# A decoder layer on eight cores: the hand-over from the last attention unit to the closing stages, rearranged on VectorE and ScalarE

## The chip, the cores and the metric

One Trainium2 chip, all 8 cores, each running the same program on its own slice of the data, with no exchange between them. The metric is the device time in microseconds of the slowest core. Below, PE is TensorE, DVE is VectorE, ACT is ScalarE, POOL is GpSimd, SP is SyncE.

## The reference

A pre-norm decoder layer on x (2 x 2048 x 512), float32, in three residual steps:

```python
x = x + attention(layernorm(x), W_q, W_k, W_v, W_o)   # 16 heads of 32, rotary q and k, softmax over 2048 keys
x = x + gelu(layernorm(x) @ ctx.T) @ ctx              # ctx: 77 x 512, gelu in its tanh form
x = x + clip(layernorm(x) @ sign(W_f).T * scale + bias, -100, 100)
```

## The kernel before

Each core has 512 query rows of one batch entry and all 2048 keys. A first stage (`project`) makes q, k and v. The second (`attend`) is one `Block` in which every engine runs its own instruction list; semaphores tie the lists together. Nothing reorders them: an engine that waits holds back all that stands behind it in its list.

**Units and steps.** The 512 rows are two halves of 256 rows, the 16 heads four chunks of 4 heads; `attend` goes through `NU` = 8 units (a half and a chunk each), of `KT` = 16 key tiles, so `NSTEP` = 128 steps. In step s PE makes scores (L1041), ACT exponentiates them into `pr` (two ACTIVATEs of 512 columns a step, L1153), and PE multiplies values by them (`values`, L1063) into PSUM bank `OV`, columns 0 to 255; columns 256 to 511 collect the row sums of the exponentials. Most row sums are first added up over key tiles in SBUF: POOL adds tiles into `psum_p` (L1281), in the last unit DVE adds tiles 2, 4, 6, 8, 10 and 12 into `psum_d` (`add_tile`, L1193), and PE sends the two sums through a product with `ones` (`row_sums`, L1050). In the last unit tiles 14 and 15 go to PE directly. PE's last group of the last unit, `values(127)`, waits for the last addition into `psum_d` and then for the last into `psum_p`, and only then raises `pv` to `NSTEP`.

**End of a unit.** ACT copies bank `OV` to SBUF (`evacuate`, L1131, `od`), DVE makes the reciprocal of the row sums (`invert`, L1202, `rc`) and multiplies (`multiply`, L1207, `aT`), ACT rounds to float16 (`high`, L1136), POOL makes the remainder (`low`, L1266, `aP`), and PE multiplies by `woT` (`attention_out`, L844). The last unit does this in two parts of 128 rows (t = 0, 1), and nothing of attention runs beside it.

**Closing stages** (`Tail`), per half and per tile t of 128 rows: output product (L844), residual and layer norm (L925 to L937), transposes (L853), copies to float16 pairs (L892, L942), context scores (L862), gelu (L899, L903, L947), context product (L870), residual and norm again, transposes, feed forward (L880), scaling (`scale`, L955), and `finish` (L961 bias, L963 clip, L965 residual), then the store. For half 0 all of this is spread over steps 94 to 125 of attention; on DVE the two `finish` calls of half 0 stand at the end of steps 124 and 125. DVE's `add_tile(s - 2)` puts the addition of key tile 10 in step 124 (ahead of the first `finish`) and that of tile 12 in step 126. For half 1 the stages follow the last unit.

**Idle products.** `keep_busy` (L1092) is a run of 15 matmuls whose result nobody reads. It stands in PE's list before the last unit's output products, before the first transposes and before the second transposes of half 1. PE's list is in order, so the real product behind it waits for all 15.

**Tables.** ACT's function tables are loaded on their own where a function needs them; `gelu(0)` stands inside attention, between exponentials, and `gelu(1)` in the closing stages.

Of the kernel before, what the change touches and what calls it, by code (L numbers as in the profile page):

```python
# [21 lines left out]
F32 = mybir.dt.float32  # L22
F16 = mybir.dt.float16
ALU = mybir.AluOpType
ACT = mybir.ActivationFunctionType
# [3 lines left out]
P = 128  # L29
# [20 lines left out]
QH = NQ // HALVES  # L50
UQ = HC * QH
NU = HALVES * CH
QT = QH // P
NSTEP = NU * KT
# [4 lines left out]
NT = QH // P  # L59
# [25 lines left out]
def adds_done(tiles, s):  # L85
# [10 lines left out]
OV = 3  # L96
# [6 lines left out]
TAIL_AT = {("wo", 0): (94, 98), ("xt", 0): (105, 106), ("ctx", 0): (109, 109), ("co", 0): (112, 113),  # L103
           ("xt", 1): (120, 120), ("ff", 0): (122, 123)}
TAIL_LAG = 1
# [81 lines left out]
def count(kind, u, k=0, t=0):  # L187

    return USE_AT[kind, u, k, t][0] + 1
# [785 lines left out]
def attend(nc, sb, sem, ps, ident, v_all, mxs, stacks, ring, late, out):  # L975


    with ExitStack() as st:
        stacks.ks.append(sb("ks2", [MR + 1, HC, S], F16, st))
        qs, ks = stacks.qs, stacks.ks  # L980
        ones = sb("ones", [P, DK], F32, st)
        psum_p = sb("psum_p", [P, 2, UQ], F32, st)
        psum_d = sb("psum_d", [P, UQ], F32, st)
        pr = sb("pr", [P, NP, 2, UQ // 2], F32, st)
        od = sb("od", [P, 2, 2 * QH], F32, st)
        rc = sb("rc", [P, QH], F32, st)
        aT = sb("aT", [P, CH, NQ], F32, st)
        aP = sb("aP", [P, 2, CH, NQ], F16, st)
        ones_ok, ks2_ones, sc, ex, pv, od_ok = (sem(n, st) for n in ("ones_ok", "ks2_ones", "sc", "ex", "pv", "od_ok"))
# [13 lines left out]
        with nc.Block() as block:  # L1003
# [122 lines left out]
            @block.scalar  # L1126
            def _(act):
                def evacuate(u):
                    act.wait_ge(pv, KT * (u + 1))
                    after(act, on_ok, u - 1)  # L1130
                    act.activation(od[:, u % 2, :], ps[:, OV, :], ACT.Copy).then_inc(od_ok, 1)  # L1131

                def high(u):
                    for n, c, _, q in parts(u):
                        act.wait_ge(on_ok, n + 1)
                        act.activation(aP[:, 0, c, q], aT[:, c, q], ACT.Copy).then_inc(a_hi, 1)  # L1136

                def gelu(f):
                    for t in range(NT):
                        tl.gelu(act, f, t)  # L1140
                        tl.gelu_high(act, f, t)

                for s in range(NSTEP):
                    u, k = s // KT, s % KT
                    for half in range(2):
                        act.wait_ge(sc, 2 * s + half + 1)
                        if half == 0:
                            after(act, pv, s - NP + 1)
                            if s >= NP and (s - NP) % KT in pool_tiles((s - NP) // KT):
                                act.wait_ge(ps_p, adds_done(pool_tiles, s - NP))  # L1150
                            if s >= NP and (s - NP) % KT in dve_tiles((s - NP) // KT):
                                act.wait_ge(ps_d, adds_done(dve_tiles, s - NP))
                        act.activation(pr[:, s % NP, half, :], ps[:, sc_bank(s, half), :], ACT.Exp, scale=SM_SCALE).then_inc(ex, 1)  # L1153
                    if u >= 1 and k == EVACUATE_AT:
                        evacuate(u - 1)
                    if u >= 1 and k == multiply_at(u - 1) + 1:
                        high(u - 1)
                    if s == 24:
                        late.high_context(act)
                    for t in range(NT):  # L1160
                        for n in range(2):
                            if s == TAIL_AT["xt", n][t]:
                                tl.high(act, 0, n, t)
                    if s == TAIL_AT["ctx", 0][-1]:
                        gelu(0)
                evacuate(NU - 1)
                high(NU - 1)
                for t in range(NT):
                    tl.high(act, 1, 0, t)
                gelu(1)  # L1170
                for t in range(NT):
                    tl.high(act, 1, 1, t)

            @block.vector
            def _(dve):
                def add_sums(use):
                    u = use.u
                    sums = od[:, u % 2, QH:2 * QH]
                    dve.wait_ge(od_ok, u + 1)
                    ring.wait_used(dve, use)  # L1180
                    dve.tensor_tensor(sums, ps[:, ring.bank(use), 0:QH], sums, ALU.add).then_inc(ring.freed, 1)

                def add_tile(s):
                    u, k = s // KT, s % KT
                    i = dve_tiles(u).index(k)
                    dve.wait_ge(ex, 2 * s + 2)
                    if i == 1:
                        after(dve, pv, KT * u)
                        first = pr[:, (s - k + dve_tiles(u)[0]) % NP, :, :].rearrange("p a n -> p (a n)")
                    else:  # L1190
                        dve.wait_ge(ps_d, adds_before(dve_tiles, u) + i - 1)
                        first = psum_d[:, :]
                    dve.tensor_tensor(psum_d[:, :], first, pr[:, s % NP, :, :].rearrange("p a n -> p (a n)"), ALU.add).then_inc(ps_d, 1)  # L1193

                def invert(u, t):
                    if u < NU - 1:
                        dve.wait_ge(ring.freed, count("sum", u))
                    else:
                        dve.wait_ge(od_ok, NU)
                    after(dve, on_ok, u)  # L1200
                    q0 = t * P
                    dve.reciprocal(rc[:, q0:q0 + P], od[:, u % 2, QH + q0:QH + q0 + P]).then_inc(rc_ok, 1)  # L1202

                def multiply(u, part):
                    _, c, here, q = part
                    dve.wait_ge(rc_ok, QT * u + here.stop // P)
                    dve.tensor_tensor(aT[:, c, q], od[:, u % 2, here], rc[:, here], ALU.mult).then_inc(on_ok, 1)  # L1207

                def do(use):
                    if use.kind == "mm":  # L1210
                        mxs.reduce(dve, use)
                    elif use.kind == "turn":
                        mxs.negate(dve, use)
                    elif use.kind == "sum":
                        add_sums(use)
                    elif use.kind in ("wo", "co"):
                        tl.residual(dve, use, int(use.kind == "co"))
                    elif use.kind == "xt":
                        tl.low(dve, use)
                    elif use.kind == "ctx":  # L1220
                        tl.gelu_low(dve, use)
                    else:
                        tl.scale(dve, use)

                def tail_of(s):
                    return [use for use in STEP_USES[s] if (use.kind, use.k) in TAIL_AT] if s >= 0 else []

                for s in range(NSTEP):
                    for use in tail_of(s - TAIL_LAG):
                        do(use)  # L1230
                    for use in STEP_USES[s]:
                        if use not in tail_of(s):
                            do(use)
                    u, k = s // KT, s % KT
                    if s >= 2 and (s - 2) % KT in dve_tiles((s - 2) // KT)[1:]:
                        add_tile(s - 2)
                    if u >= 1 and k in invert_at(u - 1):
                        invert(u - 1, invert_at(u - 1).index(k))
                    if u >= 1 and k == multiply_at(u - 1):
                        multiply(u - 1, *parts(u - 1))  # L1240
                    for t in range(NT):
                        for n, stage in enumerate(("wo", "co")):
                            if s == TAIL_AT[stage, 0][t] + TAIL_LAG + STATS_LAG:
                                tl.normalise(dve, 0, n, t)
                        if s == TAIL_AT["ff", 0][t] + TAIL_LAG + 1:
                            tl.finish(dve, 0, t)
                for t, part in enumerate(parts(NU - 1)):
                    invert(NU - 1, t)
                    multiply(NU - 1, part)
                for use in STEP_USES[NSTEP]:  # L1250
                    do(use)
                    if use.kind in ("wo", "co") and use.t == NT - 1:
                        for t in range(NT):
                            tl.normalise(dve, 1, int(use.kind == "co"), t)
                    if use.kind == "ff":
                        tl.finish(dve, 1, use.t)
# [96 lines left out]
```

## Time and profile before

| | us |
|---|---|
| median of 3 runs (lowest, highest) | 415.93 (415.57, 416.64) |
| the profiled execution, its own time | 413.93 |
| its span, slowest core (core 6) | 412.1 |
| spans of the 8 cores | 405.2 to 412.1 |
| PE, DVE, ACT, POOL busy on core 6 | 359.6, 295.8, 214.6, 282.9 |

The span runs from the first to the last instruction of the slowest core; the execution's own time is 1.8 us longer. In the timelines each instruction shows its start, its duration and the idle time of its engine before it; what it waited for stands behind the arrow.

### The profile page before, as it was taken

The page shows a single profiled execution, that of the slowest core. Times are in us where ns is not written, and L with a number is a line of the kernel's source. Part 1 is how long each engine was busy: PE and PEld are TensorE (multiplying, and loading weights), DVE is VectorE, ACT ScalarE, POOL GpSimd, SP SyncE. Part 2 cuts the span into 40 slices and gives each one's busy share as a digit, 9 for nine tenths or more (in the row PEclk, how much of TensorE's full clock was granted, in tenths as well). Part 3 has the DMA queues.
Part 4 walks back from the last instruction along what each step waited for, and adds up shares of the span by engine and source line. Part 5 has one row for each costly group of instructions (what it writes and reads, how often), then busy time and mean ns, then how long its engine had stood idle before and what let it go on. Part 6 is the DMA issues. An engine that isn't in the chain of part 4 may idle for free.

```text
span 412.1 us, 7275 instructions; the slowest of 8 cores (405.2 to 412.1 us)
## 1 busy us (share of the span) xinstructions
PE 359.6 (87%) x2881; PEld 179.0 (43%) x2881; DVE 295.8 (72%) x340; ACT 214.6 (52%) x385; POOL 282.9 (69%) x142
## 2 busy tenths in 40 slices
PE   0899949979499989999999999999979999597973
PEld 0444524434143345554554555555535554243341
DVE  3889566573079917778878899797986855788666
ACT  1565634433102437777666767667644687463030
POOL 1069677869800829998999999999986897735210
PEclk9999977999879999999999999999999999989899
DMA  7962459925997009700380000000000000001001
GB/s 214 305 202 77 153 151 100 210 79 110 124 124 237 18 12 128 201 2 2 50 107 2 0 2 2 2 2 2 0 3 2 2 2 2 2 0 52 0 2 51
DMA packets 16937, 28.14 MB, mean 68 GB/s; under 512 B 1835, under 2 KB 10299, under 8 KB 16264
## 3 DMA queue, kind: packets, MB, share of 16 engines
q1 hardware_dynamic: 16904, 27.68, 32.1%
q8 instruction: 23, 0.38, 0.4%
q14 instruction: 10, 0.08, 0.1%
HBM read 21.35 MB, written 6.29 MB: 67 GB/s over the span
## 4 chain that ended last, share of the span: by engine, by line
PE 40%; DVE 11%; issue 4%; DMA 3%; ACT 3%; POOL 1%; SPq 1%; ACTq 0%; DVEq 0%; POOLq 0%
PE ps L1063 12%; PE ps L1041 10%; PE ps L295 9%; PE ps L1050 4%; DMA ks<-k_scr 3%; DVE rmax L311 3%; PE ps L844 2%; PE ps L1092 1%; DVE y L961 1%; ACT pr L1153 1%; DVE psum_d L1193 1%; DVE rc L1202 1%; ACT od L1131 1%; DVE y L965 1%; DVE xh L937 1%
## 5 line engine op out<-in xcount | busy, mean ns | idle before, releaser
L1281 POOL TENSOR_TENSOR psum_p<-psum_p,pr 128x1024 f32<-128x1024 f32 x69 | 165.0, 2391 | 27.4 <-ACT pr L1153 20.0
L311 DVE TENSOR_REDUCE rmax<-ps 128x2 f32<-128x1024 f32 x128 | 150.1, 1215 | 45.5 <-PE ps L295 45.3
L1153 ACT ACTIVATE pr<-ps 128x512 f32<-128x512 f32 x256 | 139.9, 600 | 69.6 <-PE ps L1041 65.8
L1041 PE MATMUL ps<-qs,ks 97*128 97x256 f16 x512 | 87.0, 275 | 3.0 <-ACT pr L1153 1.7
L295 PE MATMUL ps<-ks,qs 96*128 96x512 f16 x256 | 77.6, 384 | 9.2 <-DMA ks<-k_scr 6.6
L1063 PE MATMUL ps<-pr,v_all 128*32 128x256 f32 x1024 | 72.9, 388 | 2.4 <-ACT od L1131 2.4
L1041 PEld LDWEIGHTS ps<-qs,ks 97*128 97x128 f16 x512 | 44.6, 97 | 56.7 <-issue 14.4
L599 PE MATMUL ps<-wvT,xT 128*128 128x512 f16 x192 | 46.9, 387 | 2.3 <-DVE prod L496 2.3
L585 PE MATMUL ps<-xT,wkT 128*128 128x512 f16 x192 | 46.1, 396 | 0.9 <-DVE xT L485 0.8
L1063 PEld LDWEIGHTS ps<-pr,v_all 128*32 128x32 f32 x1024 | 26.9, 110 | 28.1 <-ACT pr L1153 9.9
L295 PEld LDWEIGHTS ps<-ks,qs 96*128 96x128 f16 x256 | 23.8, 99 | 21.3 <-DVE rmax L311 8.3
L599 PEld LDWEIGHTS ps<-wvT,xT 128*128 128x128 f16 x192 | 19.0, 99 | 26.1 <-issue 4.6
L722 POOL TENSOR_TENSOR prod<-raw,tab 128x1024 f32<-128x1024 f32 x10 | 23.7, 2371 | 8.8 <-issue 8.8
L585 PEld LDWEIGHTS ps<-xT,wkT 128*128 128x128 f16 x192 | 19.0, 101 | 24.3 <-issue 3.8
L564 PE MATMUL ps<-ident,xin 128*128 128x128 f32 x64 | 14.0, 332 | 17.7 <-DVE xin L474 10.9
L649 ACT ACTIVATE v_all<-ps 128x512 f32<-128x512 f32 x16 | 9.2, 594 | 36.0 <-PE ps L599 36.0
L758 POOL TENSOR_SCALAR wfT<-prod 128x2048 f16<-128x2048 f32 x1 | 7.1, 7105 | 24.0 <-DMA prod<-in_wf 24.0
L501 DVE TENSOR_TENSOR pair<-prod,pair 128x1024 f16<-128x1024 f32 x10 | 17.1, 1709 | 8.2 <-ACT pair L644 8.2
L1050 PE MATMUL ps<-pr,ones 128*32 128x256 f32 x296 | 22.7, 379 | 0.0
L725 POOL TENSOR_TENSOR prod<-prod 128x512 f32<-128x512 f32 x10 | 17.9, 1790 | 5.6 <-DVE prod L496 4.9
L714 POOL TENSOR_TENSOR rstd<-var,power 128x4 f32<-128x4 f32 x4 | 6.3, 1582 | 22.2 <-DVE var L469 22.2
L1281 POOL TENSOR_TENSOR psum_p<-pr 128x1024 f32<-128x1024 f32 x8 | 18.9, 2358 | 3.2 <-ACT pr L1153 3.2
(87 smaller groups left out, 363.4 us busy)
## 6 DMA issues: line engine op xcount, KB each, us to landing
ks<-k_scr SPq DMA_DIRECT2D x24, 256.0 KB, 11.1
k_scr<-pair SPq DMA_DIRECT2D x32, 128.0 KB, 2.5
xin<-in_x SPq DMA_DIRECT2D x3, 1024.0 KB, 10.4
qs<-q_scr SPq DMA_DIRECT2D x12, 128.0 KB, 8.8
xin<-in_x SPq DMA_DIRECT2D x4, 256.0 KB, 4.0
v_all<-in_wk SPq DMA_DIRECT2D x1, 1024.0 KB, 8.3
tab<-in_cos SPq DMA_DIRECT2D x4, 256.0 KB, 8.2
tab<-in_sin SPq DMA_DIRECT2D x4, 256.0 KB, 8.6
```

The costliest lines, as they stand in the source:

```text
L295: ins = pe.matmul(self.ring.ps[:, self.ring.bank(use) + i, :], self.stacks.qs[0:SR, f, c * HC + h, use.qt * P:(use.qt + 1) * P], self.stac ...
L311: dve.tensor_reduce(self.rmax[:, use.u % 2, use.h:use.h + 2, use.qt, use.kb], self.ring.slot(use), AX_X, ALU.max).then_inc(self.ring.freed, 1)
L501: dve.tensor_tensor(pair[:, p, 1, :, :], prod[:, p, EC:OC + 1, :], pair[:, p, 0, :, :], ALU.subtract).then_inc(plo, 1)
L585: ins = pe.matmul(ps[:, into, :], wT[m][:, r, c, col:col + P], xT[:, k, n, c, :], start=(c == 0 and i == 0), stop=(c == CH - 1 and i == 2))
L599: ins = pe.matmul(ps[:, into, :], xT[:, r, n, c, t * P:(t + 1) * P], wT[2][:, k, c, :], start=(c == 0 and j == 0), stop=(c == CH - 1 and j ...
L722: pool.tensor_tensor(prod[:, p, ES:OS + 1, :], raw[:, p, :, :], sin, ALU.mult).then_inc(sin_ok, 1)
L725: pool.tensor_tensor(prod[:, p, EC, :], prod[:, p, EC, :], prod[:, p, OS, :], ALU.subtract).then_inc(re_ok, 1)
L1041: ins = pe.matmul(ps[:, sc_bank(s, half), i * QH:(i + 1) * QH], ks[c % 3][:, h, k * P:(k + 1) * P], qs[:, f, c * HC + h, :], start=True, s ...
L1050: ins = pe.matmul(ps[h * DK:(h + 1) * DK, bank, col:col + QH], ones[:, :], p[h], start=start, stop=start, skip_group_check=True, tile_posi ...
L1063: ins = pe.matmul(ps[h * DK:(h + 1) * DK, OV, 0:QH], v_all[:, k, d0:d0 + DK], p[h], start=(k == 0), stop=(k == KT - 1), skip_group_check=T ...
L1153: act.activation(pr[:, s % NP, half, :], ps[:, sc_bank(s, half), :], ACT.Exp, scale=SM_SCALE).then_inc(ex, 1)
L1281: pool.tensor_tensor(acc, first, pr[:, s % NP, :, :].rearrange("p a n -> p (a n)"), ALU.add).then_inc(ps_p, 1)
```

## The change

Four edits, all in `attend`:

- On DVE the two `finish` calls of half 0 leave the loop over steps and stand behind it, so behind the last `add_tile`.
- ACT no longer copies the last unit's `OV` bank to `od`.
- `invert` and `multiply` of the last unit read PSUM bank `OV` themselves; `invert` waits for `pv` to reach `NSTEP` in place of `od_ok`.
- ACT runs a gelu on one element (`warm`) right behind the last exponential.

```diff
@@ attend @@
+        warm = sb("warm", [P, 1], F32, st)
@@ scalar @@
-                evacuate(NU - 1)
+                act.wait_ge(ones_ok, 1)
+                act.activation(warm[0:1, :], ones[0:1, 0:1], ACT.Gelu_apprx_tanh)
                 high(NU - 1)
@@ vector @@
                 def invert(u, t):
+                    q0 = t * P
                     if u < NU - 1:
                         dve.wait_ge(ring.freed, count("sum", u))
+                        sums = od[:, u % 2, QH + q0:QH + q0 + P]
                     else:
-                        dve.wait_ge(od_ok, NU)
+                        dve.wait_ge(pv, NSTEP)
+                        sums = ps[:, OV, QH + q0:QH + q0 + P]
                     after(dve, on_ok, u)
-                    q0 = t * P
-                    dve.reciprocal(rc[:, q0:q0 + P], od[:, u % 2, QH + q0:QH + q0 + P]).then_inc(rc_ok, 1)
+                    dve.reciprocal(rc[:, q0:q0 + P], sums).then_inc(rc_ok, 1)
@@
-                    dve.tensor_tensor(aT[:, c, q], od[:, u % 2, here], rc[:, here], ALU.mult).then_inc(on_ok, 1)
+                    values = ps[:, OV, here] if u == NU - 1 else od[:, u % 2, here]
+                    dve.tensor_tensor(aT[:, c, q], values, rc[:, here], ALU.mult).then_inc(on_ok, 1)
@@
-                        if s == TAIL_AT["ff", 0][t] + TAIL_LAG + 1:
-                            tl.finish(dve, 0, t)
+                for t in range(NT):
+                    tl.finish(dve, 0, t)
                 for t, part in enumerate(parts(NU - 1)):
                     invert(NU - 1, t)
                     multiply(NU - 1, part)
```

## Rows read from the trace of the kernel before

**Rows 1.** The page, part 4: shares of the span in the chain, by line.
```profile
PE ps L1063 12%; PE ps L1041 10%; PE ps L295 9%; PE ps L1050 4%; DMA ks<-k_scr 3%; DVE rmax L311 3%; PE ps L844 2%; PE ps L1092 1%; DVE y L961 1%; ACT pr L1153 1%; DVE psum_d L1193 1%; DVE rc L1202 1%; ACT od L1131 1%; DVE y L965 1%; DVE xh L937 1%
```
**Rows 2.** Spans and granted clock of cores.
```profile
core 0: 407.6 us, clock 0.973
...
core 6: 412.1 us, clock 0.970
```
**Rows 3.** The chain in order of time, core 6: start, us, what.
```profile
378.39 1.23 DVE psum_d L1193
...
380.73 5.00 PE ps L1092 x15
```
**Rows 4.** Timeline of PE, core 6: start us, us, instruction, idle before.
```profile
379.66 0.64 PE L1050 MATMUL ps<-psum_d,ones 128*32 128x256 f32 x8 [2.15 <-DVE psum_d L1193]
...
390.74 0.63 PE L853 MATMUL ps<-ident,xh 128*128 128x128 f32 x4 [0.48 <-DVE xh L937]
...
392.87 0.83 PE L862 MATMUL ps<-xT,ctxT 128*77 128x128 f16 x12 [0.52 <-DVE xT L942]
...
396.67 3.40 PE L1092 MATMUL ps<-wfT 128*128 128x512 f16 x15
400.41 0.63 PE L853 MATMUL ps<-ident,xh 128*128 128x128 f32 x4 [0.33 <-DVE xh L937]
```
**Rows 5.** Timeline of DVE, core 6.
```profile
370.25 2.85 DVE L961 TENSOR_TENSOR y<-y,fbi 128x512 f32<-128x512 f32 x1
373.13 0.78 DVE L963 TENSOR_SCALAR y<-y 128x512 f32<-128x512 f32 x1
...
381.43 0.95 DVE L1202 RECIPROCAL rc<-od 128x128 f32<-128x128 f32 x1 [1.82 <-ACT od L1131]
...
386.51 0.69 DVE L925 SCALAR_TENSOR_TENSOR xr<-ps,xo 128x512 f32<-128x512 f32 x1 [2.62 <-PE ps L844]
```
**Rows 6.** The instructions on tile y, core 6: duration ns min/median/max, first and last start.
```profile
L955 DVE TENSOR_TENSOR y<-ps,fsc x4: 675/680/692, 367.9 to 407.1; 128x512 f32<-128x512 f32 x4
L961 DVE TENSOR_TENSOR y<-y,fbi x4: 678/693/2854, 370.2 to 407.8; 128x512 f32<-128x512 f32 x4
L963 DVE TENSOR_SCALAR y<-y x4: 426/428/780, 373.1 to 408.5; 128x512 f32<-128x512 f32 x4
```
**Rows 7.** Timeline of POOL, core 6.
```profile
369.14 3.40 POOL L1281 TENSOR_TENSOR psum_p<-psum_p,pr 128x1024 f32<-128x1024 f32 x1 [2.57 <-ACT pr L1153]
372.51 1.12 POOL L1266 TENSOR_TENSOR aP<-aT,aP 128x256 f16<-128x256 f32 x1
373.59 2.54 POOL L1281 TENSOR_TENSOR psum_p<-psum_p,pr 128x1024 f32<-128x1024 f32 x1
383.12 0.43 POOL L1266 TENSOR_TENSOR aP<-aT,aP 128x128 f16<-128x128 f32 x1 [6.99 <-ACT aP L1136]
384.31 0.43 POOL L1266 TENSOR_TENSOR aP<-aT,aP 128x128 f16<-128x128 f32 x1 [0.76 <-ACT aP L1136]
```
**Rows 8.** Timeline of ACT, core 6.
```profile
369.80 2.06 ACT L1153 ACTIVATE pr<-ps 128x512 f32<-128x512 f32 x4 [0.42 <-PE ps L1041]
...
380.80 0.60 ACT L1131 ACTIVATE od<-ps 128x512 f32<-128x512 f32 x1 [6.53 <-PE ps L1050]
...
393.00 1.28 ACT L899 ACT_TABLE_LOAD   x1
394.30 0.27 ACT L899 ACTIVATE gf<-ps 77x128 f32<-77x128 f32 x1
```
**Rows 9.** Core 0: one piece of its chain, then one row of its PE timeline.
```profile
377.96 3.34 PE ps L1092 x15
...
386.32 0.63 PE L853 MATMUL ps<-ident,xh 128*128 128x128 f32 x4 [0.23 <-DVE xh L937]
```
**Rows 10.** Stretches of core 6: us, busy of PE, PEld, DVE, ACT, POOL, granted clock, DMA share, GB/s.
```profile
381.00:382.00 1.00, 1.00 (x4) 0.38 (x3) 0.57 (x1) 0.39 (x1) 0.00 (x0) 0.50 0.00 0
...
390.00:392.00 2.00, 1.16 (x9) 0.72 (x8) 1.14 (x3) 0.60 (x1) 0.80 (x1) 1.00 0.00 0
```

## The prediction

> **What bounds the kernel now.** I read the spans of the cores first, then the page's chain by line, then the chain in order of time from 370 us on, then the timelines of the four engines over the same stretch, and last the tile `y` and the granted clock. The core views say that the slowest core, 6, ends 4.5 us behind core 0 [rows 2], so a change has to be read for both kinds of core. Over the whole span PE's matmuls lead the chain [rows 1]; the change touches none of that. It touches the 40 us after the last scores, and there the chain in order of time is to be read as a relay: the two `finish` calls of half 0 on DVE, the last addition into `psum_d` at 378.39 [rows 3], PE's row sums from 379.66, for which PE had stood idle 2.15 us [rows 4], then 5.00 us of idle products [rows 3], then the output product and the residual at 386.51 [rows 5].
>
> Two things there are worth a stop. First, `finish` is slow only because POOL works beside it: L961 takes 0.69 us in the median but 2.85 us at 370.25 [rows 5, 6], and it ends 0.6 us after POOL's addition ends (369.14 + 3.40 = 372.54) [rows 7]. L963 at 373.13 takes 0.78 in place of 0.43, and ends 0.2 us after POOL's L1266 ends at 373.63 [rows 5, 7]. So on this kernel a DVE instruction with only SBUF operands waits until POOL's running one is over, and the other way round; and DVE, when it is waiting at that moment, goes first. Second, the 15 idle products took 5.00 us on core 6 and 3.34 us on core 0 [rows 3, 9]: on core 6 the granted clock was 0.50, that is 1.2 GHz, at 381 to 382 [rows 10], after PE's 2.15 us of idling. So on core 6 the product waits for the idle products (380.73 + 5.00 = 385.73) although its operand was there from 383.12 + 0.43 = 383.55 on [rows 7].
>
> The times below are on core 6's clock, against its span of 412.1 us; the execution's own time is 413.93, the median of the runs 415.93, 2.0 above it. I take differences from the profile to the median.
>
> **`finish` behind the last addition.** Nothing is added or dropped on DVE, six instructions change places with one. The addition for tile 12 needs step 124's exponentials, the first two of the four at 369.80, so about 370.9 [rows 8]. POOL's addition holds DVE off until 372.54. With DVE first at that moment the addition (1.23 [rows 3]) ends at about 373.7, in place of 379.62: six microseconds earlier. Behind it POOL's L1266 slips from an end at 373.63 to about 374.2. PE needs it for its product at about 375, and the last POOL addition, which needs to be over before PE's last row sums, slips too, see below; both have cover of 0.8 us or so. PE's idle 2.15 us then has no cause: both sums are there when it comes to them at 377.5, `pv` comes at 380.73 - 2.15 = 378.6, and the idle products follow at once. If POOL's last addition ended after 378, each microsecond of that would be given back.
>
> Where does DVE stand then? L961 (t = 0) is tried at 373.7, goes in when L1266 ends, about 374.2, ends at 374.7. POOL's last addition (2.36 us when undisturbed: 372.54 less the 1.0 us that DVE held it off, from rows 7; it took 2.54 at 373.59 with a short wait) runs 374.7 to 377.05. L963 waits for it, ends 377.3, L965 378.0, and the second `finish` (0.69 + 0.43 + 0.69 [rows 6], L965 of L961's form) ends at 379.9. So DVE, not PE, now sets the start of the reciprocals: 379.9 in place of 381.43 [rows 5]. Were POOL to go first at each moment, it would be 380.3; were there no collisions at all, `pv` at 378.6.
>
> **Reading PSUM.** The copy at 380.80 with its 0.60 us and two hand-overs is gone [rows 8]: 381.43 - 380.73 = 0.70 us between `pv` and the reciprocal become about 0.05. With DVE busy until 379.9 this is hidden entirely behind `finish`; it is worth up to 0.65 us only if `finish` were over by `pv`. The instructions themselves: no row has a reciprocal from PSUM. The nearest pair is L955 (one operand in PSUM, median 680 ns) against L961 (both in SBUF, 693) [rows 6]: equal within 0.02. The fixed part of such an instruction is 0.15 us (1.23 for 1024 columns and 0.69 for 512 leave that [rows 3, 6]); were it doubled by PSUM, the four instructions would cost 0.6 us more, and if they went as the pair does, 0.05 less. I take 0, by the nearer row.
>
> The Trainium skill, page VectorE: DVE Perf Modes, section on the TRN2 errata, gives 120 cycles of fixed cost from PSUM and 58 from SBUF, which would make the four instructions an estimated 0.26 us dearer in all; the pair L955 and L961 shows no such difference in this kernel.
>
> **From the reciprocals to the residual.** From the reciprocal's start to the end of POOL's remainder for t = 0 is 383.55 - 381.43 = 2.12 us, for t = 1 384.74 - 381.43 = 3.31 [rows 5, 7]. So `aP` is ready at 382.0 and 383.2. The idle products at full clock (3.34 [rows 9]) end at 378.6 + 3.34 = 381.9, just in front. PE's product for t = 0 starts at 382.1, and the residual, 0.78 us behind a product's start (385.73 to 386.51), at 382.9. The product for t = 1 starts at 383.3 and ends at about 384.0; the second idle run (3.40 less a short overlap) ends at 387.3. The transposes of t = 0 came 4.23 us behind the residual (386.51 to 390.74 [rows 4, 5]): 387.1, so the idle products hold them until 387.3. Against 390.74 this is **3.4 us on a core like 6**. On a core like 0 the transposes came 386.32 - 377.96 = 8.36 us behind `pv` of before, now they come 387.3 - 380.73 = 6.6 behind the same point: **1.8 us**.
>
> **Gelu early.** The table load is 1.28 us at 393.00, and the gelu follows it at 394.30 [rows 8]. Its operand came with the context scores, at 392.87 + 0.83 = 393.70 [rows 4], so the load costs 0.55 us on the path of tile 0. Behind the last exponential (380.80 less 6.53 of idling, 374.3) the load has six idle microseconds of ACT to lie in; without that cover it would cost its 1.28. The `high` and the copies that follow need no other table: none is loaded between the gelu at 394.30 and the end. But the third idle run starts behind tile 1, whose gelu the load does not hold, and ends at 396.67 + 3.40 = 400.07, 0.34 before the transposes at 400.41 [rows 4]. So the gain is between 0.34 and 0.55; I take 0.4, the idle run being the nearer row.
>
> The Trainium skill, page ScalarE: Activation LUTs, section What ACT_TABLE_LOAD costs, adds a drain of 1.38 us to the load's 1.28. By it an estimated 2.66 us would be taken out of ACT's way, most of it on the path. The trace shows the gelu starting 0.02 us behind the load.
>
> **The sum.** A core whose clock fell: 3.4 + 0.4 = 3.8 us. A core whose clock did not: 1.8 + 0.4 = 2.2. Core 6's span becomes 408.3. Which kind the slowest core is in the timed runs, I cannot see: in the profile it was of the first kind, but core 6 would have been the last without its 1.7 us too. I take the middle, 3.0: 415.93 - 3.0 = **412.9 us**. The store of half 0 starts some 1.4 us later and costs nothing: `y` is not written again until behind the transposes at 400.41 [rows 4].
>
> **Rivals.**
> - *The clock falls anyway.* PE's idling before `pv` is gone, which speaks against; but small gaps of 0.3 and 0.7 us now stand around the output products. If the first idle run still took 5.00 us, it would end at 383.6, the residual would start at 384.4, the transposes at 388.6: 2.1 + 0.4 = 2.5 us gained on core 6, about 413.4 us. A chance of 0.11.
> - *POOL is starved.* If DVE won every turn from 372.5 on, `finish` would be over at 377.4, POOL's L1266 only at about 378, with PE's product behind it, and POOL's addition at 380.3, so `pv` at 380.9. All that is left is the gelu's 0.4, minus 0.2, on a core like 0, and the clock's 1.7 besides on one like 6: 414.0 to 415.7, mostly within the bound of 0.3%. For it: DVE went first twice. Against it: POOL got in between L963 and L965 at 373.59, in the 0.02 us between two dependent DVE instructions. 0.06.
> - *It does not do what it says:* a wait that the trace does not show keeps the row sums where they are, 415 to 416. PE names `psum_d` as its releaser with 2.15 us. 0.02.
> - *The other side: the clock goes down and stays down through the closing stages.* PE is the sparser there for having less to wait beside. At half clock each idle run takes 3.34 us more, three of them in the path. Slower by over 1.25 us begins where 3.0 + 1.25 = 4.3 us are lost, so with two of the three runs at 1.2 GHz; with all three and the real products it is 7 us or more, 420. Against it: at 390 to 392 the clock is 1.00 with PE busy 1.16 of 2 us [rows 10]. 0.03.
>
> **How the numbers follow.** The forecast case has 0.78. About 0.3% (1.25 us) is what a measurement of this kernel can tell from no change. Faster by more: 0.78 + 0.11 and a little of the starved case, 0.90. Within: 0.07. Slower: 0.03. The range: 3.8 us gained and the 0.36 by which the lowest run lay under the median give 411.7, and 2.2 less the upper price of PSUM operands (0.6) gives 414.3; POOL going first (0.4) and the clock's rival lie inside. I set 411.6 to 414.3.
>
> **What would show it.** DVE's last L1193 ends near 3.4 us after the last but one, PE's row sums follow without a gap, the reciprocals start straight behind L965 with DVE not idle, the first idle run takes 3.34 us on all cores, no table load behind the last reciprocal, and the transposes of t = 0 start as the second idle run ends. Wrong it would be through a first idle run of 5 us, a POOL addition that ends after 378, or a reciprocal of clearly over 0.95 us.

## The result, and the profile after

The changed kernel took 410.69 us (409.73 to 411.78, four executions) beside 415.9 us (415.57 to 416.64): a ratio of 0.9873 with an interval of 0.9841 to 0.9904. The forecast was 412.9 us and its range ended at 411.6, so it was faster as forecast, and by more than the range held: 5.2 us where 3.0 stood. Two later comparisons of the same pair gave 0.9926 (0.9868 to 0.9984) and 0.9878 (0.9842 to 0.9915).

Spans of the cores after; core 5 is the one shown.

```profile
core 1: 409.0 us, clock 0.970
...
core 5: 409.5 us, clock 0.968
core 6: 407.0 us, clock 0.975
```

PE's timeline of the changed kernel, core 5, answers to [rows 4].

```profile
378.76 0.61 PE L1051 MATMUL ps<-pr,ones 128*32 128x256 f32 x8
379.19 0.61 PE L1051 MATMUL ps<-psum_d,ones 128*32 128x256 f32 x8
379.62 0.61 PE L1051 MATMUL ps<-psum_p,ones 128*32 128x256 f32 x8
380.17 3.41 PE L1093 MATMUL ps<-wfT 128*128 128x512 f16 x15
383.50 0.82 PE L844 MATMUL ps<-woT,aP 128*128 128x512 f16 x3
384.69 0.82 PE L844 MATMUL ps<-woT,aP 128*128 128x512 f16 x3 [0.37 <-POOL aP L1271]
...
388.68 0.63 PE L853 MATMUL ps<-ident,xh 128*128 128x128 f32 x4
...
397.79 0.63 PE L853 MATMUL ps<-ident,xh 128*128 128x128 f32 x4
```

The 2.15 us of idling ahead of the sum of `psum_d` are gone, and the idle run takes 3.41 us. It ends just as the first product's operand comes. The granted clock in the stretch that was at 0.50 in [rows 10]:

```profile
380.00:382.00 2.00, 2.00 (x17) 0.89 (x10) 1.93 (x4) 0.00 (x0) 0.00 (x0) 1.00 0.33 131
382.00:384.00 2.00, 2.00 (x11) 0.71 (x9) 1.72 (x4) 0.49 (x2) 0.42 (x1) 1.00 0.33 131
```

DVE on core 5, against [rows 5]; then POOL, against [rows 7].

```profile
372.78 2.53 DVE L1195 TENSOR_TENSOR psum_d<-psum_d,pr 128x1024 f32<-128x1024 f32 x1 [0.77 <-ACT pr L1154]
375.23 1.16 DVE L961 TENSOR_TENSOR y<-y,fbi 128x512 f32<-128x512 f32 x1
376.43 2.46 DVE L963 TENSOR_SCALAR y<-y 128x512 f32<-128x512 f32 x1
378.93 0.69 DVE L965 TENSOR_TENSOR y<-y,xr 128x512 f32<-128x512 f32 x1
...
381.32 0.95 DVE L1206 RECIPROCAL rc<-ps 128x128 f32<-128x128 f32 x1
382.31 0.29 DVE L1212 TENSOR_TENSOR aT<-ps,rc 128x128 f32<-128x128 f32 x1
```

```profile
371.01 3.22 POOL L1286 TENSOR_TENSOR psum_p<-psum_p,pr 128x1024 f32<-128x1024 f32 x1 [3.10 <-ACT pr L1154]
374.18 1.66 POOL L1271 TENSOR_TENSOR aP<-aT,aP 128x256 f16<-128x256 f32 x1
375.81 2.80 POOL L1286 TENSOR_TENSOR psum_p<-psum_p,pr 128x1024 f32<-128x1024 f32 x1
```

This is the turn-taking of the prediction: the addition waits for POOL's until 374.2, L961 for L1271, and L963 sits out POOL's last addition, which ends at 378.61. The reciprocal starts with no idle time before it: DVE sets its start. And ACT, against [rows 8]:

```profile
374.07 2.07 ACT L1154 ACTIVATE pr<-ps 128x512 f32<-128x512 f32 x4 [0.34 <-PE ps L1042]
376.15 1.28 ACT L1168 ACT_TABLE_LOAD   x1
377.45 0.20 ACT L1168 ACTIVATE warm<-ones 1x1 f32<-1x1 f32 x1
...
391.69 0.27 ACT L899 ACTIVATE gf<-ps 77x128 f32<-77x128 f32 x1 [0.76 <-PE ps L862]
```

**One measure for all that follows.** The cores reach their last exponential at very different times: 369.3 to 374.3 us before, 372.6 to 376.1 in this execution after. What is behind it hardly varies. Measured from the end of a core's last exponential (here 374.07 + 2.07 = 376.14) to the end of its span (409.5), core 5 after has a tail of 33.4 us; core 6 before has 412.1 - 374.3 = 37.8 [rows 2, 8]. Over all eight cores:

| | tail, first idle run at full clock | tail, with a clock fall in it |
|---|---|---|
| before | 35.9 to 36.1 (5 cores) | 37.7 to 37.8 (3 cores) |
| after | 33.3 to 33.8 (8 cores) | none |

So 2.6 us on most cores of the first kind and 4.4 on one of the second; core 1 after, with 33.8, gained 0.4 less. In the list below every tail is that of the profiled execution of the kernel named. The comparisons of times on the later chips are wide, because cores there often ran at a lower granted clock through large parts of an execution, whatever the kernel; an undisturbed core below is one whose own mean granted clock was 0.955 or more, and a mean span is that over all such cores of all executions.

### The profile page after: what moved, and what is told of

Its sections match the earlier page's. It is cut to its first block, busy times and chain, and to the rows that moved or that the text cites. A ratio compares the mean times of both kernels' runs of the same rounds, so it can differ in the third digit from the quotient of the medians.

```text
span 409.5 us, 7274 instructions; the slowest of 8 cores (405.9 to 409.5 us)
## 1 busy us (share of the span) xinstructions
PE 358.8 (88%) x2881; PEld 178.6 (44%) x2881; DVE 294.1 (72%) x340; ACT 214.3 (52%) x385; POOL 283.6 (69%) x142
## 4 chain that ended last, share of the span: by engine, by line
PE 46%; DVE 9%; issue 4%; ACT 3%; POOL 1%; ACTq 0%; DVEq 0%; POOLq 0%
PE ps L1064 14%; PE ps L1042 12%; PE ps L295 9%; PE ps L1051 4%; DVE rmax L311 4%; PE ps L844 2%; PE ps L1093 2%; PE ps L880 1%; ACT pr L1154 1%; ACT od L1132 1%; DVE aT L1212 1%; PE ps L853 1%; DVE rc L1206 1%; DVE xh L937 1%; POOL psum_p L1286 1%
## 5 line engine op out<-in xcount | busy, mean ns | idle before, releaser
L1064 PE MATMUL ps<-pr,v_all 128*32 128x256 f32 x1024 | 74.1, 393 | 2.4 <-ACT od L1132 2.4
L585 PE MATMUL ps<-xT,wkT 128*128 128x512 f16 x192 | 44.8, 388 | 1.5 <-DVE xT L485 1.5
L501 DVE TENSOR_TENSOR pair<-prod,pair 128x1024 f16<-128x1024 f32 x10 | 16.0, 1597 | 10.4 <-ACT pair L644 10.4
L714 POOL TENSOR_TENSOR rstd<-var,power 128x4 f32<-128x4 f32 x4 | 5.3, 1334 | 23.6 <-DVE var L469 23.6
```

The costliest lines, as they stand in the source:

```text
L501: dve.tensor_tensor(pair[:, p, 1, :, :], prod[:, p, EC:OC + 1, :], pair[:, p, 0, :, :], ALU.subtract).then_inc(plo, 1)
L585: ins = pe.matmul(ps[:, into, :], wT[m][:, r, c, col:col + P], xT[:, k, n, c, :], start=(c == 0 and i == 0), stop=(c == CH - 1 and i == 2))
L1064: ins = pe.matmul(ps[h * DK:(h + 1) * DK, OV, 0:QH], v_all[:, k, d0:d0 + DK], p[h], start=(k == 0), stop=(k == KT - 1), skip_group_check=T ...
```

## Experiments

**The kernel before, again (b_same).** No edit.

> The kernel before once more, to see how much of the difference is chance. Theory A (the tail alone moved): from the last exponential to the end each core takes 35.9 to 36.1 us where the first idle run takes 3.4 us and 37.7 to 37.8 where it takes 5.1, as in the first profile, and the moment of the last exponential varies by several us from core to core and from execution to execution; ratio to before 1.000 within 0.5%. Rival B (the changed kernel also shortens what lies before the last exponential): here the last exponential comes as in the first profile, 369 to 374 us, in all executions.

432.94 us beside 432.76, far above the first comparison on both sides, for the reason given above. Tails 35.9 to 36.0 on six cores, 37.6 and 38.0 on two, so the measure carries over to another chip. The three kernels that follow ran on this chip too, beside the same 432.76 us: medians of 429.70 (e_finish), 426.83 (e_psum) and 425.68 us (e_gelu). Nothing is read from these times; the tails decide. The last exponential came at 378.9 us or later on every core, so rival B is not tested by this run.

**Only `finish` behind the last addition (e_finish).**

```diff
-                        if s == TAIL_AT["ff", 0][t] + TAIL_LAG + 1:
-                            tl.finish(dve, 0, t)
+                for t in range(NT):
+                    tl.finish(dve, 0, t)
```

> Only the finish calls of half 0 behind the last addition; the copy to od and the late table load stay. Theory A: DVE is busy with finish until 5.2 us behind the last exponential, and the copy (PE done at 4.1, plus 0.7) is over by 4.8, so the copy is hidden and the reciprocal starts at 5.2 as in the changed kernel. The tail is that of the changed kernel plus the table load's 0.55: 33.9 to 34.2 us on all cores, no slow idle run. Gain over before 2.0 us on a core whose clock did not fall, 3.8 on one where it did. Rival (the copy matters): tail 34.5 or more.

Tails 33.9 to 34.0 on all eight cores, no slow idle run. Core 3: ACT copies from 378.24 to 378.84, and DVE is still at `finish` until 379.35.

```profile
378.24 0.60 ACT L1131 ACTIVATE od<-ps 128x512 f32<-128x512 f32 x1 [4.17 <-PE ps L1050]
```

```profile
378.66 0.69 DVE L965 TENSOR_TENSOR y<-y,xr 128x512 f32<-128x512 f32 x1
379.27 0.95 DVE L1202 RECIPROCAL rc<-od 128x128 f32<-128x128 f32 x1
```

The copy is hidden, as theory A had it: this edit alone gives 2.0 us on a core whose clock had not fallen, and 3.8 where it had.

**Only the last unit from PSUM (e_psum).** The changed kernel with `finish` back in its steps and without `warm`.

```diff
-                evacuate(NU - 1)
...
-                        dve.wait_ge(od_ok, NU)
+                        dve.wait_ge(pv, NSTEP)
+                        sums = ps[:, OV, QH + q0:QH + q0 + P]
```

> Only the last unit from PSUM; finish and table load as before. Theory A: the reciprocals start 0.65 us earlier, but the idle run ends 3.4 us (or 5.0) behind the row sums and holds the output product, so nothing reaches the end: tail 35.9 to 36.1 and 37.7 to 37.8, no difference within 0.1 us. Rival (the hand-over is on the path): tail shorter by 0.6.

Tails 36.0 on seven cores and 37.7 on one: nothing gained. The reciprocal starts 6.35 us behind the last exponential in place of 6.98, and the residual at 10.41 as before (10.41). Core 3, whose row sums end at 378.20:

```profile
378.27 0.96 DVE L1203 RECIPROCAL rc<-ps 128x128 f32<-128x128 f32 x1 [1.19 <-PE ps L1050]
379.26 0.29 DVE L1209 TENSOR_TENSOR aT<-ps,rc 128x128 f32<-128x128 f32 x1
...
382.33 0.69 DVE L925 SCALAR_TENSOR_TENSOR xr<-ps,xo 128x512 f32<-128x512 f32 x1 [1.59 <-PE ps L844]
```

DVE gained 0.63 us and idled it away again before L925, since the product stands behind the idle run. The form that the rows of before lacked has its price here: 0.96 us from PSUM, 0.95 from SBUF [rows 5]. The Trainium skill, page VectorE: DVE Perf Modes, section on the TRN2 errata, would have the one from PSUM dearer by 62 cycles, an estimated 0.065 us; the measured 0.01 decides.

**Only the early gelu (e_gelu).** `evacuate(NU - 1)` stays.

```diff
+                act.wait_ge(ones_ok, 1)
+                act.activation(warm[0:1, :], ones[0:1, 0:1], ACT.Gelu_apprx_tanh)
                 evacuate(NU - 1)
```

> Only the gelu on one element behind the last exponential. Theory A: the tail is shorter by 0.55 us, the time between the context scores and the gelu that the load took: 35.4 and 37.2 us. Forecast on record: 0.4, because the third idle run was to hold the transposes. Rival: 0.34 or less.

Tails 35.4 to 35.6 on four cores, 37.2 to 37.5 on four. The second transposes of tile 0 come 23.75 us behind the last exponential in place of 24.30: 0.55 us. The forecast's cap of 0.34 did not hold, as the third idle run itself started 0.2 us earlier (20.35 in place of 20.57). The load had held tile 1 as well, by way of PE's list: its context product stands behind that of tile 0. On core 0 of before the six matmuls of both run as one piece; on core 1 of e_gelu the first three start 0.56 us sooner behind the last exponential, and the last three wait for an operand of their own.

```profile
390.95 1.46 PE L870 MATMUL ps<-ctxr,gT 77*128 77x512 f16 x6 [0.69 <-DVE gT L947]
```

```profile
389.71 0.81 PE L870 MATMUL ps<-ctxr,gT 77*128 77x512 f16 x3
390.70 0.81 PE L870 MATMUL ps<-ctxr,gT 77*128 77x512 f16 x3 [0.18 <-DVE gT L947]
```

The Trainium skill, page ScalarE: Activation LUTs, section What ACT_TABLE_LOAD costs, adds a drain of 1.38 us to the load; had it been in the path, an estimated 1.9 us would have come back, and 0.55 did. Core 5, the transposes starting as the idle run ends:

```profile
393.70 3.40 PE L1093 MATMUL ps<-wfT 128*128 128x512 f16 x15
397.09 0.63 PE L853 MATMUL ps<-ident,xh 128*128 128x128 f32 x4
```

**PE's gap filled, nothing moved (e_fill).** From the kernel before; `keep_busy` takes a number.

```diff
                     if k == KT - 1 and dve_tiles(u):
+                        keep_busy(9)
                         pe.wait_ge(ps_d, adds_before(dve_tiles, u + 1))
```

> The kernel before with nine more idle products (some 2 us) in PE's 2.15 us of idling ahead of the row sums of psum_d; nothing else is moved. Theory A: the clock fell on some cores because PE stood idle there, so now the first idle run takes 3.4 us on all undisturbed cores and the tail behind the last exponential is 35.9 to 36.1 us on all, 1.8 less than where it fell; the timed median falls by 1 to 1.8 us. Rival: the clock falls by another cause, two or three cores in eight keep a 5.1 us run and 37.7 us.

All eight tails are 35.9 to 36.2 us. Core 2:

```profile
376.35 2.12 PE L1093 MATMUL ps<-wfT 128*128 128x512 f16 x9
378.58 0.64 PE L1050 MATMUL ps<-psum_d,ones 128*32 128x256 f32 x8
379.04 0.61 PE L1050 MATMUL ps<-psum_p,ones 128*32 128x256 f32 x8
379.59 3.41 PE L1093 MATMUL ps<-wfT 128*128 128x512 f16 x15
```

Over all profiled executions, of the five kernels in which PE idles there (before, b_same, b_more, e_psum, e_gelu) 11 of 40 cores had the slow stretch; of the eight in which it does not (after, a_same, a_more, e_finish, e_fill, v_gap, v_more, a_idle) none of 64.

The eight cores of e_fill alone would not settle it: at 11 in 40 they would all escape by chance about once in thirteen times. But the cores can be told apart beforehand. From the start of the seventeenth last exponential ACTIVATE to the end of the last takes 19.03 to 19.90 us on the 11 cores that fell, and 19.92 or more on the 29 that did not. Among the 64 cores there are 22 at 19.90 or less, and none of them fell; one is core 2 of e_fill (19.60 us), shown above, whose last addition starts as late as on most of those that fell (4.14 us behind the last exponential; 4.01 to 4.35 on nine of the 11, 3.93 to 3.96 elsewhere). Only the idle products are new there, and its granted clock stays at 1.00. PE had idled 1.98 to 2.38 us on the 11, 1.96 to 1.98 us on the 29. So the idling is the cause of the fall, and which cores it strikes is settled by the timing in the microseconds before it.

The timed median did not show it, and the 1 to 1.8 us that were expected of it missed: ratio 1.0018 (0.9971 to 1.0066), which leaves room for 1.2 us at most. The mean span of its undisturbed cores was 408.6 us (76 cores) against 409.1 (162 cores) of before on the same chip: 0.5 less, with 0.6 to either side. 11 in 40 times 1.8, or 0.5, would be expected.

**The changed kernel again (a_same).** No edit.

> The changed kernel once more. Theory A: the change is worth 2.6 us on a core whose clock did not fall and 4.4 where it did, and the slowest of eight cores is most often one of the second kind, so the median falls by 3.5 to 4.5 us (ratio 0.989 to 0.9915); the first comparison's 5.2 us held about one more by the chance of when the cores reach the last exponential. Rival B (something ahead of the last exponential gained too): 5 us or more again, ratio 0.988 or less, and undisturbed cores reach the last exponential earlier than before.

Ratio 0.9926 (0.9868 to 0.9984), a little under the 0.989 to 0.9915 that was expected; tails 33.4 to 33.8. The mean span of undisturbed cores was 405.9 us (84 cores) beside 409.1 of before on this chip. Neither 3.5 us nor 5 is excluded by the ratio alone, so both kernels were run once more.

**Both again (b_more, a_more).** No edits.

> The kernel before a third time, to have its undisturbed cores and executions. Theory A: cores undisturbed in the clock have a mean span of 409.2 us (as pooled so far), about a third of them with a slow first idle run; executions in which all eight are undisturbed take about 413.8 us. Rival: 415.5 to 416.6 us as in the first comparison.

> The changed kernel a third time. Theory A: mean span of undisturbed cores 3.1 us under that of before, so about 406.1; undisturbed executions about 410.7 us. Rival: 5 us under, as in the first comparison.

b_more against before: 1.0007 (0.9960 to 1.0053), tails 35.9 to 36.0 on seven cores and 38.0 on one. Theory A missed here: the mean span of b_more's undisturbed cores was 410.1 us (104 cores) where 409.2 was expected, its seven executions with all eight cores undisturbed took 415.6 us where 413.8 was, and 415.6 is what the rival had. a_more: 0.9878 (0.9842 to 0.9915), tails 33.3 to 33.8, mean span of undisturbed cores 406.7 us, where 406.1 was expected. On this chip both kernels took longer than on the one of a_same, so they are compared chip by chip (all executions of before that ran there, b_more among them):

| | undisturbed cores | mean span | executions with all eight undisturbed | mean time |
|---|---|---|---|---|
| chip of a_same and e_fill: before | 162 | 409.1 | 9 | 413.4 |
| the same: after | 84 | 405.9 | 4 | 410.6 |
| chip of a_more and b_more: before | 224 | 410.2 | 16 | 415.4 |
| the same: after | 44 | 406.7 | 5 | 411.3 |

The difference is 3.2 us a core on the one (0.5 to either side) and 3.5 on the other (0.7); by execution it is 2.8 us (1.8 to either side) and 4.2 (1.0). The first comparison had 5.2, from 415.9 and 410.7. That 415.9 is near what before takes on the chip of a_more; which chip the first comparison ran on is not known.

**The second `finish` split into gaps, shorter idle runs (v_gap, v_more).** From the changed kernel. `xr` gets a copy per half, so that the last of the three instructions may come late.

```diff
-                for t in range(NT):
-                    tl.finish(dve, 0, t)
+                tl.finish(dve, 0, 0)
...
+                tl.finish(dve, 0, 1, (0,))
                 for use in STEP_USES[NSTEP]:
+                    if (use.kind, use.k, use.t) == ("xt", 0, 0):
+                        tl.finish(dve, 0, 1, (1,))
+                    if (use.kind, use.t) == ("ctx", 0):
+                        tl.finish(dve, 0, 1, (2,))
                     do(use)
...
-                keep_busy()
+                keep_busy(9)
...
-                        keep_busy()
+                        keep_busy((12, 14)[use.k])
```

> From the changed kernel: the finish of half 0's second tile is split, its three instructions put in gaps of DVE's later list (bias behind the last multiply, clip ahead of the first copy of transposes, residual ahead of the first gelu remainder; xr gets a copy per half), and the idle runs are 9, 12 and 14 products in place of 15 each. Theory: DVE is free 1.85 us earlier, the reciprocals start at once when the row sums are there (4.2 us behind the last exponential in place of 5.2), residual at 7.2 in place of 8.3, tail 32.2 to 32.5 us. Rival: the shorter idle runs let PE's clock fall and the tail is 33.4 or longer.

> The split finish and the shorter idle runs once more. Theory: 1.1 us under the changed kernel, in the mean span of undisturbed cores too (405.0), all tails 32.3 us; ratio to before 0.990.

Tails 32.3 to 32.4 us on all sixteen cores, 1.1 under the changed kernel. Ratios to before 0.9902 (0.9862 to 0.9942) and 0.9857 (0.9804 to 0.9910); mean span of undisturbed cores 404.9 (58 cores) and 405.7 (44), 1.0 and 1.1 under the changed kernel on the same chips, where 1.1 was expected (v_more's own 405.0 was missed, as the changed kernel took longer on that chip too). v_gap, core 7, PE's last row sums and DVE: DVE is free 0.69 us before the row sums come, and the 1.1 us that stood between them and the reciprocal (4.11 and 5.19 us behind the last exponential on the changed kernel) are gone.

```profile
378.77 0.61 PE L1053 MATMUL ps<-psum_p,ones 128*32 128x256 f32 x8
...
378.07 0.69 DVE L967 TENSOR_TENSOR y<-y,xr 128x512 f32<-128x512 f32 x1
379.45 0.96 DVE L1208 RECIPROCAL rc<-ps 128x128 f32<-128x128 f32 x1 [0.69 <-PE ps L1053]
...
381.84 0.68 DVE L961 TENSOR_TENSOR y<-y,fbi 128x512 f32<-128x512 f32 x1
382.56 0.69 DVE L924 SCALAR_TENSOR_TENSOR xr<-ps,xo 128x512 f32<-128x512 f32 x1
```

Only in this version does reading PSUM directly matter: the reciprocal starts 0.07 us behind the row sums (378.77 + 0.61 = 379.38), and a copy of 0.60 would lie in the path. That is worked out from these rows; no run has the split together with the copy.

**Only the shorter idle runs (a_idle).** Runs of 9, 12 and 14 on the changed kernel.

> The changed kernel with idle runs of 9, 12 and 14 products in place of 15 each and nothing else. Theory: the first product waits for POOL's remainder (7.4 us behind the last exponential, when the run of 15 ends too) and the transposes for the layer norm (12.55), so nothing is gained: tail 33.3 to 33.7 us; what the split version gained is the finish's. Rival (the runs hold the products): tail 32.9 or less. Rival (the clock falls with less to do): a stretch at 1.2 GHz in the tail and 34 us or more.

Tails 33.3 to 33.5, ratio to before 0.9884 (0.9828 to 0.9941), mean span of undisturbed cores 406.9 us (36 cores) beside 406.7 of the changed kernel on this chip: nothing gained, as theory had it. PE now waits where it had idle products to do, 1.22 us for POOL's remainder and 0.58 for the layer norm (core 0), and the clock does not fall (1.00 through both waits on all eight cores):

```profile
375.38 2.12 PE L1093 MATMUL ps<-wfT 128*128 128x512 f16 x9
378.71 0.82 PE L844 MATMUL ps<-woT,aP 128*128 128x512 f16 x3 [1.22 <-POOL aP L1271]
...
383.89 0.63 PE L853 MATMUL ps<-ident,xh 128*128 128x128 f32 x4 [0.58 <-DVE xh L937]
```

So the shorter runs gain nothing by themselves, and the 1.1 us of v_gap need the split of `finish`. The split with runs of 15 was not run. By the rows its first product would wait for the idle run: that run ends some 7.4 us behind the last exponential, while the operand, 2.12 us behind a reciprocal at 4.2, is there at 6.3.

## Why the prediction was wrong in its size

**Right: what bounds the stretch.** `finish` held the last addition back through POOL, PE idled for it, and on some cores the clock fell for that idling; e_fill shows the last. None of the 24 cores of after, a_same and a_more kept the slow run, so the rival of a clock that falls anyway is out, and with it that of a clock that stays down. POOL was not starved: the idle run starts 4.0 us behind the last exponential on every core, where it was 6.2 to 6.4 in the first profile of before. DVE and POOL take strict turns in the rows shown, so that DVE "goes first" held because DVE was the one that waited.

**Right: the copy and PSUM cost nothing and brought nothing.** e_finish and e_psum show both sides, 0.96 us against 0.95 for the reciprocal.

**Too small: the turns of DVE and POOL.** The prediction let the reciprocals start at 379.9, 5.6 us behind the last exponential (374.3); they start at 5.2 on most cores. Three things go into these 0.4 us. Some 0.2 is the core: on core 6 of before POOL and DVE stood 0.2 us later against the last exponential than on most, and a core of that sort starts its reciprocals at 5.3 (core 6 of after). Some 0.1 is POOL's last addition, which was put behind the end of L961: L961 ends at 376.39 and POOL's addition at 378.61, so with the 2.36 us of an undisturbed one it began at 376.25. And some 0.2 is the second `finish`, put at 1.9 us (its own terms, 0.69 + 0.43 + 0.69, give 1.81): from the end of the first to the reciprocal are 1.70 us (378.93 + 0.69 to 381.32), as each instruction starts a little before the one ahead is shown as ended. The case of 380.3 exists too, by the order in which the turns begin: on core 1 after, POOL's addition started at 370.15, just ahead of DVE's for tile 10 at 370.33, so both of DVE's last additions wait for POOL (4.88 us for two of 1.22), and the reciprocals start 5.6 us behind. So it went on 5 of the 24 cores of after, a_same and a_more.

```profile
370.33 4.88 DVE L1195 TENSOR_TENSOR psum_d<-psum_d,pr 128x1024 f32<-128x1024 f32 x2
375.13 2.84 DVE L961 TENSOR_TENSOR y<-y,fbi 128x512 f32<-128x512 f32 x1
```

Two readings behind these times were a little off: L963 ends 0.3 us behind L1266 and not 0.2 (373.91 and 373.63), and 3.40 less 1.0 is not 2.36; an undisturbed addition on POOL does take 2.36 (core 1 after, at 370.15).

**Too small: the gelu,** 0.55 us in place of 0.4. The step "the third idle run starts behind tile 1, whose gelu the load does not hold" left out that tile 1's context product stands behind tile 0's in PE's list (e_gelu). So without the load the third idle run started earlier too, and the cap of 0.34 moved with it. With these two, a core gained 2.6 and 4.4 us in place of 2.2 and 3.8.

**The step that put the time outside the range: from a core to the slowest core.** "I take the middle, 3.0", and a range that gave 0.36 us to the scatter of the runs. The measured sizes would have given 3.5 by the same middle. That is close to what the slowest core should gain. An estimate: to every core of the undisturbed executions of the changed kernel and its variants (after, a_same, a_more, v_gap, v_more, a_idle) add 2.6 us, and with a chance of 11 in 40 another 1.8; the mean core then gains 3.1 us and the slowest of the eight 3.4. So some 0.4 of the 2.2 us that are missing lie in the sizes.

The other 1.8 us are what the range left no room for. The lowest and highest of three runs of before (415.57, 416.64) made the scatter look far smaller than it is: its undisturbed executions took 411.8 to 415.2 us on one later chip and 413.2 to 418.0 on the other, and the means of the two, 413.4 and 415.4, lie 2 us apart. Where the two kernels are compared on one chip the gain is 2.8 us (1.8 to either side) and 4.2 (1.0), both in keeping with 3.4. The first comparison's own interval, 0.9841 to 0.9904, is 4.0 to 6.6 us and does not hold 3.4. So it is likely, but not shown, that its rest is scatter, and why before stood high in just these four executions is left open.

Did the change also move anything ahead of the last exponential? It does touch that stretch, since the first `finish` stood in step 124. But the last nine exponential ACTIVATEs take 5.80 us from the first's start to the last's end on each of the 104 cores of all profiles, with and without the change. On core 6 of before they begin at 368.5, ahead of that `finish`. And within a chip the mean spans give 3.2 and 3.5 us a core (0.5 and 0.7 to either side), beside the 3.1 of the tails.

## What to carry to other kernels

Where cores arrive at a stage at scattered times, cut the trace at an event just ahead of the changed stretch and compare from there: here that gave one edit's worth to 0.1 us, on chips whose timed medians could not tell 1 us. An elementwise step that is not urgent belongs behind the one that another engine waits for, and best into the waits of a later list; check each move for the next thing in line, as DVE was here, since it decides which of the other edits are worth anything. Compare only executions on the same chip: between two chips the kernel before differed by 1.1 us in the mean span of a core. And a forecast of the slowest of eight cores needs the scatter between executions in its range, not the spread of three runs.

## What the runs showed of the hardware

- Some 2 us of idling of PE, between fp32 products with weights of 32 columns, went with a stretch at 1.2 GHz (granted clock 0.50) on 11 of 40 cores; with 9 idle products in it, or without the gap, there was none on any of 64. Shorter gaps (1.22 and 0.58 us) in the same place did nothing in eight cores.
- DVE and POOL, where both have elementwise work on SBUF, take strict turns by whole instructions. A clip (tensor with constants, one SBUF input) waits for POOL as the additions do: 2.46 us at 376.43 in place of 0.43.
- A reciprocal of 128 columns takes 0.95 us, three times the multiply's 0.29, and reads PSUM at the same price (0.96).
- A table load of 1.28 us started 0.01 us behind an ACTIVATE, and the ACTIVATE that needed it 0.02 us behind the load (376.15 and 377.45 in after).
